# A cross-interaction tower on one core: the MLP's batches of blocks regrouped, and whole-tile products from an earlier unit on

## What was changed

The batches of the MLP are regrouped: blocks 0, 1-2, 3-4 and 5-6 at steps from 24, 72, 120 and 168, in place of blocks 0-1, 2-3, 4-5 and 6 at steps from 48, 96, 144 and 168. There are three batches of two blocks and one of one block in both, and the tail stays block 7. VectorE's products are made in whole tiles of 1024 columns from unit 7 on, in place of unit 11.

```diff
-HALVES = range(11)
+HALVES = range(7)
...
-BATCHES = [(0, 2, 48), (2, 2, 96), (4, 2, 144), (6, 1, 168)]
+BATCHES = [(0, 1, 24), (1, 2, 72), (3, 2, 120), (5, 2, 168)]
 TAIL = (7, 1, None)
```

## The computation

```python
e = jnp.stack([tbl_0[ids[:, 0]], ..., tbl_23[ids[:, 23]]], axis=1)   # 1024 x 24 x 16
Xk = e
for W in (W0, W1, W2):
    Wr = W.reshape(24, Xk.shape[1], 64)
    Xk = jnp.einsum('bfd,bhd,fho->bod', e, Xk, Wr)
    outs.append(Xk.sum(axis=2))
h = jnp.concatenate([z, dense_ctx], axis=1)                          # z: the three sums, 192 wide
h = jnp.maximum(h @ W_top1 + b_top1, 0.0)                            # 208 -> 512
h = jnp.maximum(h @ W_top2 + b_top2, 0.0)                            # 512 -> 256
y = h @ W_top3
```

## Where the time went without the edit

| | us |
|---|---|
| median of 3 runs (lowest, highest) | 348.63 (348.6, 348.99) |
| the profiled execution's own time, and its span | 347.89, 346.0 |
| TensorE (PE) busy | 328.1, 95% of the span |
| VectorE (DVE) busy | 277.1, 80% |
| ScalarE (ACT) busy | 161.9, 47% |
| GpSimd (POOL) busy | 173.8, 50% |
| chain that ended last, by engine | PE 90%, DVE 3%, DMA 3%, ACT 2%, issue 2% |

### Its profile

The page is one execution under the profiler, slowest core; times in us unless marked ns, Lnnn a source line. Parts: engine busy times, 40 slices in busy tenths (PEclk is TensorE's granted clock), DMA queues, the critical chain, the costliest instruction groups (busy, mean ns, idle before and its releaser), DMA issues.

```text
span 346.0 us, 7258 instructions
## 1 busy us (share of the span) xinstructions
PE 328.1 (95%) x2865; PEld 151.3 (44%) x2865; DVE 277.1 (80%) x408; ACT 161.9 (47%) x261; POOL 173.8 (50%) x174
## 2 busy tenths in 40 slices
PE   2879999989999999999999999999999999999976
PEld 2752333334334543453344544543343454545536
DVE  4785899789989971998899877985999486799811
ACT  1047336546563656447535754256545653144222
POOL 5777777777777787777777787720000000000000
PEclk9999999999999999999999999999999999999999
DMA  5951686999799967997999799957998778800000
GB/s 127 172 102 19 153 225 184 232 257 243 175 238 256 281 163 173 263 237 177 252 253 240 187 226 253 224 130 164 269 250 205 184 220 224 238 1 2 2 0 4
DMA packets 38709, 62.35 MB, mean 180 GB/s; under 512 B 11744, under 2 KB 16732, under 8 KB 38676
## 3 DMA queue, kind: packets, MB, share of 16 engines
q1 hardware_dynamic: 32046, 58.62, 68.8%
q0 software_dynamic: 5440, 1.40, 3.4%
q10 hardware_dynamic: 1190, 1.88, 2.1%
HBM read 28.94 MB, written 1.48 MB: 88 GB/s over the span
## 4 chain that ended last, share of the span: by engine, by line
PE 90%; DVE 3%; DMA 3%; ACT 2%; issue 2%; ACTq 0%; DVEq 0%
PE ps L923 47%; PE ps L907 9%; PE ps L881 4%; PE ps L960 4%; PE ps L993 4%; PE ps L1005 3%; PE ps L979 3%; PE ps L911 3%; PE ps L951 3%; PE ps L861 2%; DMA ta<-in_tbl_dram 2%; PE ps L841 2%; PE ps L850 1%; DVE prod L700 1%; PE ps L1014 1%
## 5 line engine op out<-in xcount | busy, mean ns | idle before, releaser
L406 POOL DMA_INDIRECT emb<-in_tbl_dram,ids_sb x170 | 173.6, 1021 | 53.9 <-issue 51.5
L923 PE MATMUL ps<-prod,w 128*64 128x512 f32 x768 | 183.9, 596 | 0.0
L700 DVE TENSOR_TENSOR prod<-ta,tb 128x512 f32<-128x512 f32 x240 | 149.8, 693 | 4.9 <-PE ps L923 4.7
L923 PEld LDWEIGHTS ps<-prod,w 128*64 128x64 f32 x768 | 53.4, 136 | 82.9 <-issue 58.5
L704 DVE TENSOR_TENSOR prod<-ta,tb 128x1024 f32<-128x1024 f32 x60 | 69.3, 1226 | 4.8 <-PE ps L923 4.8
L446 ACT ACTIVATE sq<-ps 128x1024 f32<-128x1024 f32 x40 | 40.7, 1024 | 18.9 <-PE ps L881 14.4
L907 PE MATMUL ps<-sq,w 128*64 128x512 f32 x128 | 33.7, 603 | 0.0
L710 DVE TENSOR_REDUCE z1h<-ps 128x32 f32<-128x512 f32 x16 | 11.0, 688 | 21.7 <-ACT x1s L471 21.5
L440 ACT ACTIVATE xp<-ps 72x1024 bf16<-72x1024 bf16 x15 | 14.5, 1015 | 21.9 <-PE ps L861 21.9
L503 ACT ACTIVATE gram<-ps 128x400 f32<-128x400 f32 x30 | 13.5, 500 | 19.4 <-PE ps L960 19.0
L881 PE MATMUL ps<-xp,sel 72*64 72x512 bf16 x128 | 20.1, 384 | 1.4 <-ACT x0c L452 0.8
(11 more groups left out here) (89 smaller groups left out, 256.1 us busy)
## 6 DMA issues: line engine op xcount, KB each, us to landing
ta<-x1s SPq DMA_DIRECT2D x120, 256.0 KB
tb<-x0d SPq DMA_DIRECT2D x45, 512.0 KB, 8.0
emb<-in_tbl_dram,ids_sb POOLq DMA_INDIRECT x170
x0d<-x0c ACTq DMA_DIRECT2D x15, 96.0 KB
w<-in_W_slots_dram SPq DMA_DIRECT2D x2, 384.0 KB, 8.7
wt<-in_W_top_dram SPq DMA_DIRECT2D x1, 512.0 KB
ta<-in_tbl_dram ACTq DMA_DIRECT2D x5, 78.1 KB
w<-in_W_tiles_dram SPq DMA_DIRECT2D x1, 384.0 KB, 9.7
```

The costliest lines, as they stand in the source:

```text
L406: pool.indirect_dma_start(emb[:, k % NEMB, f, :], None, t[f"tbl_{SLOTS[f]}"], bass.IndirectOffsetOnAxis(ap=ids_sb[:, F * k + f:F * k + f + ...
L700: nc.vector.tensor_tensor(prod[:, g % 2, j, cols], a0(i)[:, p, :] if u == 0 else ta[:, u % 2, i, cols], tb[:, u % 3, j, cols], ALU.mult).t ...
L923: ins = nc.tensor.matmul(ps[H * p:H * p + H, X2B + u % 2, :], w1[:, q, :], prod[:, g % 2, j, NH * p:NH * p + NH], start=q == 0, stop=q == ...
```

## Forecast, written ahead of the run

The prediction took TensorE to bound the kernel through nearly all steps. Saving half of 1.3 us of waiting and half of 1.4 us of idle time gave 348.6 - 1.3 = 347.3 us, between 344.9 and 350.3.

## Measured

Change in run time: +5.1%.

The kernel with the change takes 367.36 us (median; 365.55 to 375.55), beside 348.62 us before; the ratio is 1.051, with an interval of 1.048 to 1.054. It is 18.7 us slower, outside the predicted range. Executions of the changed kernels differ by several us among themselves, and the profiled execution of the kernel with the regrouping alone is its slowest, 359.24 us against a median of 353.41.

What follows compares the result with a forecast made beforehand.

Steps and rivals of the forecast that it cites:

- TensorE bounds the kernel: Nearly all steps: TensorE is the limit, so VectorE's change counts only where TensorE waits for products, about 1.3 us.
- About 7.7 us of VectorE's work goes: Units 7 to 10: one 1226 ns product replaces two 693 ns halves, saving 0.16 us in each of 48 steps.
- Half of 1.3 us of waiting for products and half of 1.4 us of idle time in units 2 and 3: TensorE's real waiting for products, and its idle time where a block's MLP share moves in; half of each counted as saved.
- Two of the stretches: Profile stretches read as units 2 and 3 (TensorE 1.4 us idle) and units 6 and 7 (VectorE full for 21 us).
- Taking the double batch out of units 4 and 5: VectorE stood idle there for 8 us of 21; moving the batch was to make the two engines' work more even.
- The danger that was named: Units 2 and 3: first batch's MLP waits for VectorE's third-layer sum, 4.2 us; 350.7 us if half stays; slower: chance 0.3.

## Afterwards

### Why the prediction was wrong

The main cause is the gathers. GpSimd gathers the embedding rows of later blocks beside VectorE's products, one gather of 128 rows every 1.25 us, up to 228 us of the span in the kernel before. A gather that starts in a run of VectorE products with both inputs in SBUF can be held until the run ends. With half products (512 columns) that happened twice in the kernel before (4.8 and 6.1 us). The change made whole products (1024 columns) from unit 7 on (a unit is 64 of the 1024 samples), beside the gathers of blocks 6 and 7: one gather lasted 17.36 us and ended 0.82 us behind a run of 15 products, the last gather ended at 261.3 us in place of 228.0, ScalarE stood 14.3 us for block 7's rows and TensorE 10.6 us for ScalarE. Whole products alone, with the batches as before, took 361.1 us or more in each of four executions, against 348.7. In the profiled executions, with both parts of the change and without the gathers of blocks 6 and 7, the time from unit 7 on was 174.3 us, against 187.4 with them; with the regrouping and half products it was 175.9. So the whole products cost TensorE nothing by themselves, and the 13.1 us between the first two (187.4 - 174.3) came by way of the gathers. The unit with the wait took 32.5 us in place of 19.2: TensorE stood 10.6 us, and it was busy 2.7 us longer, with its clock at half (1.2 in place of 2.4 GHz) until 270.2 us, 5.4 us after the wait had ended.

The Trainium skill, "SBUF — State Buffer", section "Who interferes with whom", says that a VectorE instruction with two SBUF inputs contends with a GpSimd instruction that reads SBUF. The Trainium skill, "SBUF — State Buffer", section "Summary: rules for kernel authors", says that the second of the two to issue blocks until the first finishes. The trace agrees for most gathers (they read their row numbers from SBUF): 18 of the 21 that began inside a whole product waited at most for that product's end. The longest was blocked over 15 products and not one. Why a few are held to the end of a run and the others not stays open.

The second cause is the regrouping, about 5 us. Alone it took 353.4 us, against 348.7; with the gathers of blocks 4 to 7 left out as well it still took 354.1, where the kernel before without them took 348.4, so this part doesn't come from late rows of those blocks. (Rows of block 3 came 2.8 us late there; in the changed kernel's profile ScalarE waits for no rows of blocks 3 to 6, and unit 7 begins as late, at 176.2 us.) In the profile of the run without them TensorE waits 2.7 us in unit 5 for a z1 sum (the sum over a unit's first layer, which VectorE makes). That sum stands at the end of a chain of ScalarE's and VectorE's work in a fixed order, which ends 17.2 us after the unit's start, and 17.4 us in the kernel before. There the second half of a double batch, 4.65 us of the MLP, gave TensorE work in the meantime; without it TensorE waits. Its clock falls to half for 3.4 us after that. This is read from the traces; no run moved that batch alone. By the start of unit 7 the regrouped kernel is 6.7 us behind (176.4 against 169.7). Of these, 2.7 us are TensorE's longer standing and 4.0 us its longer busy time, of which 1.7 us is MLP work done earlier (13.0 us on the MLP's lines by then, against 11.3); the rest lies mostly in unit 5, where the clock is at half.

Point by point:

- TensorE bounds the kernel, so what the change does to VectorE counts only where TensorE waits for products: this is the step that failed. It took VectorE's instructions to matter to TensorE alone, and the gathers stand in no term of the sum. VectorE's instructions also decide when GpSimd's gathers get through, and the gathers ran until 228 us beside the products, with 17 us to spare for block 7 (245.1 - 228.0). The trace of the kernel before had the sign: the longest of the 170 gathers lasted 6.1 us, where the median was 0.945.
- About 7.7 us of VectorE's work goes: mis-sized. Busy time fell from 277.1 to 273.1 us, by 4.0. Neighbouring products overlap by some 0.07 us each: 240 halves with a mean of 693 ns are 149.8 us busy, 0.624 each, and 108 wholes are 124.9, 1.156 each, so a step gains 0.09 and not 0.16 us.
- Half of 1.3 us of waiting for products and half of 1.4 us of idle time in units 2 and 3 are saved: neither came. TensorE's idle times that a product ended were 16.8 us in 53 before and 15.2 us in 46 after, 0.32 and 0.33 us each. The 1.4 us is a wait for ScalarE's copy of x2 (the second layer's result), and it stands in both kernels; from 65 to 85 us TensorE was busy for 18.59 us after and 18.58 before.
- Two of the stretches don't hold the units that they were read for. By the trace's records of the contraction, unit 2 begins at 73.8 us and unit 4 at 107.6, so 65 to 85 us is units 1 and 2; unit 7 begins at 169.6 us, so the stretch from 169 to 190 us, in which VectorE was full, is units 7 and 8 and not 6 and 7, where the double batch went.
- Taking the double batch out of units 4 and 5, where VectorE stood idle for 8 us, makes the work of the engines more even: the wrong way round. That idle time was mostly one wait of 7.1 us for ScalarE's split of block 4's rows, so it was no slack of VectorE's own. The double batch there filled TensorE's time until the chain behind that split was through; without it TensorE waited 2.8 us.
- The danger that was named, TensorE waiting in units 2 and 3 for the third layer's sum of the first batch, did not come: TensorE has no such wait there, and one of 0.4 us in the whole span, later. The price that was put on it, 350.7 us, lay outside the stated range. What that sum's place did do was to stand ahead of a run of 16 half products beside which a gather was held for 10.1 us, in four of the five profiled executions with the regrouping (not in that of the changed kernel).

### What to carry to other kernels

Before changing the length or order of VectorE's instructions, look at what GpSimd does in the same stretch: if it issues gathers there, their longest and not their mean duration, and the spare time between the last gather of a block and its first use, say what can go wrong. Here 17 us to spare held against holds of 5 to 6 us and not against one of 17 us with others of 4 to 7 us. And idle time of VectorE in an engine-by-engine table is not slack to be filled if VectorE is waiting there for another engine: look first at what ends the wait, and at which work covers it for the engine that bounds the kernel.

### What the runs showed of the hardware

- A gather that begins inside a product is mostly served at that product's end, also inside a run: one that began 0.07 us into a whole product took 1.96 us and ended 0.82 us behind it, with the next product already under way. A few are held to the end of the run, and these too end 0.82 or 0.83 us behind the last product, whether that is the 10th half (6.1 us) or the 15th whole product (17.4 us). A reduction of 0.69 us from PSUM let a held one in (held from 218.32, it ended at 222.13, 0.87 us after the reduction's start at 221.26); reductions of 0.20 us between products did not free one that was held (6.5 us).
- Most gathers pass beside products without delay, 0.94 to 0.95 us in the median in every kernel. Forty-eight reductions that only added work to VectorE brought 10.6 us back, with a product and its reduction every 1.26 us beside a gather every 1.25 us. That the equal pace is the reason remains an inference.
- TensorE's granted clock fell to half from 256.6 to 270.2 us, around and after the 10.6 us wait, and from 147.3 to 150.8 us after the 2.8 us wait; in the kernel before it was full from 15 us to the end of the span.
